# Attention over an adjacency with layer norm: fourteen instead of twelve tiles turned by DMA, the unit behind each split by three engines

## The edit

Units 6 and 15 join the queued units. A unit that is split and follows a queued one without being queued itself (`follows`) has its first half cast by ScalarE instead of GpSimd, and up to unit 28 the low pass of its second half made by VectorE (`lowV`). ScalarE's cast of a queued unit's second half stands behind the casts of that unit's X tile, and no longer behind the next unit's first tanh and exp; GpSimd's second low pass of that X tile stands behind its last pass of the D tile. Where a unit off the diagonal is followed by one on it and that by a split, turned one (`late`), its products of XL, and the sum that empties accX, come one step later. The steps of the residual (bias, mean, centring) are given to other units. The semaphore of the low passes is divided in two, one for GpSimd and one for VectorE.

```diff
...
@@ -174,7 +175,7 @@
         class Unit:
             pass
 
-        QUEUED = (4, 8, 11, 13, 17, 19, 22, 24, 26, 28, 30, 32)
+        QUEUED = (4, 6, 8, 11, 13, 15, 17, 19, 22, 24, 26, 28, 30, 32)
         places = [(a, k) for a in range(NB) for k in range(a + 1) if (a, k) != (NB - 2, NB - 2)]
         places.append((NB - 2, NB - 2))
         units = []
...
@@ -182,12 +183,17 @@
         for g, (a, k) in enumerate(places):
             t = Unit()
             t.g, t.a, t.k = g, a, k
+            t.late = False
             t.pair = k < a
             t.split = a >= 2 and (a, k) != places[-1]
             t.d = sum(o.split for o in units)
-            t.highA = g in QUEUED
-            t.dA = sum(o.highA for o in units)
+            t.follows = t.split and g - 1 in QUEUED and g not in QUEUED
+            t.highA = (1,) if g in QUEUED else (0,) if t.follows else ()
+            t.dA = sum(len(o.highA) for o in units)
             t.dP = 2 * t.d - t.dA
+            t.lowV = t.follows and g <= 28
+            t.lV = sum(o.lowV for o in units)
+            t.lP = 2 * t.d - t.lV
             t.q = sum(o.pair for o in units)
             t.queued = g in QUEUED
             t.m = sum(o.queued for o in units)
...
@@ -200,6 +206,8 @@
             t.tileX = tiles + 1
             tiles += 2 if t.pair else 1
             units.append(t)
+        for last, diagonal, first in zip(units, units[1:], units[2:]):
+            last.late = last.pair and not diagonal.pair and first.turned and first.split
         UNITS = len(units)
         STEPS = UNITS + 3
 
...
@@ -219,7 +227,7 @@
         last_add = {}
         for g in range(STEPS):
             p2, p3 = unit(g - 2), unit(g - 3)
-            if p3 is not None and p3.pair:
+            if p3 is not None and p3.pair and not p3.late:
                 p3.addX = adds
                 last_add[p3.k] = adds
                 adds += 1
...
@@ -227,6 +235,10 @@
                 p2.addD = adds
                 last_add[p2.a] = adds
                 adds += 1
+            if p3 is not None and p3.late:
+                p3.addX = adds
+                last_add[p3.k] = adds
+                adds += 1
 
         def previous_pair(t):
             return [o for o in units if o.pair and o.q == t.q - 1][0]
...
@@ -245,9 +257,9 @@
         FIRST = 2
         ROOTS = 3
         LATER = 5
-        BIAS = [7, 10, 11, 14, 15, 18, 21, 22]
-        MEAN = [9, 11, 13, 15, 17, 20, 22, 24]
-        CENTRE = [10, 14, 15, 18, 21, 22, 25, 25]
+        BIAS = [7, 9, 10, 14, 15, 18, 21, 23]
+        MEAN = [9, 12, 14, 15, 18, 20, 23, 25]
+        CENTRE = [10, 14, 15, 18, 20, 21, 25, 27]
         ORDER = [0, 1, 2, 3, 4, 5, 7, 6]
         LAST = UNITS - NB - 1
         FINISH = {LAST + 3 + n: n for n in range(6)}
...
@@ -280,7 +292,9 @@
                 if n >= RING:
                     for o in units:
                         if o.tileD == n - RING and o.split:
-                            sp.wait_ge(s_LD, 2 * o.d + 2)
+                            sp.wait_ge(s_LDP, o.lP + (1 if o.lowV else 2))
+                            if o.lowV:
+                                sp.wait_ge(s_LDV, o.lV + 1)
                         elif o.tileD == n - RING:
                             sp.wait_ge(s_aggD, o.g + 1)
                         if o.turned and o.tileX == n - RING:
...
@@ -413,21 +427,28 @@
             def parts_D(t):
                 if t.d >= 2:
                     pool.wait_ge(s_aggD, t.g - 1)
+                if t.lowV:
+                    pool.wait_ge(s_mD, 2 * t.g + 2)
+                    nc.gpsimd.tensor_copy(DH[t.d % 2][:, 2:C, :], M[slot(t.tileD)][:, 2:C, :]).then_inc(s_HDP, 1)
+                    pool.wait_ge(s_HDA, t.dA + 1)
+                    nc.gpsimd.tensor_tensor(DL[t.d % 2][:, 0:2, :], M[slot(t.tileD)][:, 0:2, :],
+                                            DH[t.d % 2][:, 0:2, :], ALU.subtract).then_inc(s_LDP, 1)
+                    return
                 for h in range(2):
                     part = slice(2 * h, 2 * h + 2)
-                    if t.queued and h == 1:
-                        low_queued(t, 1)
-                    if h == 0 or not t.highA:
+                    if h not in t.highA:
                         pool.wait_ge(s_mD, 2 * t.g + h + 1)
                         nc.gpsimd.tensor_copy(DH[t.d % 2][:, part, :], M[slot(t.tileD)][:, part, :]).then_inc(s_HDP, 1)
                     if t.queued and h == 0:
                         low_queued(t, 0)
-                    if h == 1 and t.highA:
+                    if h in t.highA:
                         pool.wait_ge(s_HDA, t.dA + 1)
                     else:
-                        pool.wait_ge(s_HDP, t.dP + h + 1)
+                        pool.wait_ge(s_HDP, t.dP + (h if not t.highA else 0) + 1)
                     nc.gpsimd.tensor_tensor(DL[t.d % 2][:, part, :], M[slot(t.tileD)][:, part, :],
-                                            DH[t.d % 2][:, part, :], ALU.subtract).then_inc(s_LD, 1)
+                                            DH[t.d % 2][:, part, :], ALU.subtract).then_inc(s_LDP, 1)
+                    if t.queued and h == 1:
+                        low_queued(t, 1)
 
             for J in range(LATER, NB):
                 sums_of_squares(J)
...
@@ -539,11 +560,11 @@
                 act.wait_ge(s_mX, 2 * t.q + h + 1)
                 nc.scalar.activation(XSH[:, part, :], M[slot(t.tileX)][:, part, :], ACT.Copy).then_inc(s_XSH, 1)
 
-            def high_D(t):
-                part = slice(2, C)
+            def high_D(t, h):
+                part = slice(2 * h, 2 * h + 2)
                 if t.d >= 2:
                     act.wait_ge(s_aggD, t.g - 1)
-                act.wait_ge(s_mD, 2 * t.g + 2)
+                act.wait_ge(s_mD, 2 * t.g + h + 1)
                 nc.scalar.activation(DH[t.d % 2][:, part, :], M[slot(t.tileD)][:, part, :], ACT.Copy).then_inc(s_HDA, 1)
 
             def mean(J):
...
@@ -573,16 +594,17 @@
                 for h in range(2):
                     if g not in FINISH or h == 0:
                         exponentials(t, h)
-                    if h == 0 and p1 is not None and p1.queued:
-                        high_D(p1)
                     if g in FINISH and h == 0:
                         exponentials(t, 1)
+                    if t.follows and h == 1:
+                        high_D(t, 0)
                     if t.queued and h == 1:
                         high_queued(t, 0)
                     if p1 is not None and p1.turned:
                         high_X(p1, h)
                     if t.queued and h == 1:
                         high_queued(t, 1)
+                        high_D(t, 1)
                     if g in PREP and g > 1 and h == 0:
                         J = PREP[g]
                         operand(J, TZ[:, 0, :])
...
@@ -793,6 +815,14 @@
                     nc.vector.tensor_tensor(XL[t.q % 2][:, k, :], TZ[:, k % 2, :], XH[t.q % 2][:, k, :],
                                             ALU.subtract).then_inc(s_LX, 1)
 
+            def low_D(t):
+                dve.wait_ge(s_HDP, t.dP + 1)
+                if t.d >= 2:
+                    dve.wait_ge(s_aggD, t.g - 1)
+                dve.wait_ge(s_mD, 2 * t.g + 2)
+                nc.vector.tensor_tensor(DL[t.d % 2][:, 2:C, :], M[slot(t.tileD)][:, 2:C, :], DH[t.d % 2][:, 2:C, :],
+                                        ALU.subtract).then_inc(s_LDV, 1)
+
             def add_X(t):
                 part = flat(acc[:, block_of(t.k), :])
                 dve.wait_ge(s_aggX, t.q + 1)
...
@@ -831,7 +861,7 @@
 
             for g in range(STEPS):
                 t, p1, p2, p3 = unit(g), unit(g - 1), unit(g - 2), unit(g - 3)
-                if p3 is not None and p3.pair and g < UNITS:
+                if p3 is not None and p3.pair and not p3.late and g < UNITS:
                     add_X(p3)
                 if g == UNITS:
                     reciprocal_of_std(slice(0, C * LATE), 1)
...
@@ -850,6 +880,8 @@
                         add_X(p2)
                     if g in FINISH and h == 0 and t.pair:
                         masked_X(t, 1)
+                    if p3 is not None and p3.late and h == 1:
+                        add_X(p3)
                     if p1 is not None and p1.turned:
                         low_X(p1, h)
                     if g in PREP and g > 1 and h == 0:
...
@@ -857,6 +889,8 @@
                         value_low(PREP[g], by_chunk(TZ[:, 1, :]))
                     if g == 0 and h == 0:
                         sums_of_squares(3)
+                if t is not None and t.lowV:
+                    low_D(t)
                 if g == 0:
                     largest_weight()
                     sums_of_squares(4)
...
@@ -988,18 +1022,20 @@
                     pe.wait_ge(s_acc, previous_close(t).addD + 1)
                 for c in range(C):
                     m = C * t.k + c
-                    if c == 2 and t.highA:
+                    if c % 2 == 0 and c // 2 in t.highA:
```

(17 more changed lines are left out.)

## The computation

```python
y = jnp.linalg.norm(x, axis=-1, keepdims=True)        # x: 4096 x 128, adj: 4096 x 4096 of 0 and 1
A = x @ x.T / (y @ y.T)
A = jnp.tanh(A * b / 8.0) * 8.0
A = jnp.exp(A) * adj
A = A / jnp.sum(A, axis=-1, keepdims=True)
x = _layernorm(x + (A @ x) @ W.T + bias)               # all in float32
```

## Where the time went without the edit

| | |
|---|---|
| time, median of 3 runs (lowest to highest) | 337.62 us (337.38 to 337.72) |
| the profiled execution: its own time, its span | 336.96 us, 335.2 us |
| TensorE, matmuls busy | 319.0 us (95%) |
| GpSimd busy | 278.4 us (83%) |
| ScalarE busy | 255.5 us (76%) |
| VectorE busy | 246.1 us (73%) |
| queue that carries the loads and the turns, share of 16 DMA engines | 79.1% |
| granted TensorE clock, mean over the span | 0.998 |
| TensorE's cosines waiting for VectorE's masks | 3.1 us in 9 waits |

### Its profile

How to read it: one execution, slowest core, us unless ns; L and a number is a source line. 1 busy time by engine, 2 the same in 40 slices (tenths; PEclk the granted TensorE clock), 3 DMA queues, 4 the chain that set the end, 5 groups by cost and what they waited for, 6 DMA issues and landing times.

```text
span 335.2 us, 4809 instructions
## 1 busy us (share of the span) xinstructions
PE 319.0 (95%) x1646; PEld 170.0 (51%) x1646; DVE 246.1 (73%) x363; ACT 255.5 (76%) x428; POOL 278.4 (83%) x200
## 2 busy tenths in 40 slices
PE   6899999999999999999999999989999999999994
PEld 5555544555455445544555554444545455464564
DVE  4999985679567685579777477686868678687776
ACT  6877696678867979678968759776869669788595
POOL 2551369978999999999999999999998969879745
PEclk9999999999999999999999999999999999999999
DMA  6999946976696499968499888869999997924006
GB/s 190 409 414 416 419 205 123 380 282 252 117 383 252 79 303 320 306 281 330 108 305 331 225 364 290 208 269 248 397 205 372 248 363 234 305 38 87 2 2 250
DMA packets 63480, 86.43 MB, mean 258 GB/s; under 512 B 51552, under 2 KB 52320, under 8 KB 55264
## 3 DMA queue, kind: packets, MB, share of 16 engines
q1 hardware_dynamic: 63312, 86.06, 79.1%
q10 hardware_dynamic: 144, 0.07, 0.1%
HBM read 71.43 MB, written 2.10 MB: 219 GB/s over the span
## 4 chain that ended last, share of the span: by engine, by line
PE 61%; ACT 11%; POOL 10%; DVE 7%; issue 4%; DMA 3%; SPq 2%; DVEq 0%
PE S L946 17%; PE accX L1022 6%; PE accX L1021 6%; PE accX L1032 6%; PE accD L1003 6%; PE accD L995 6%; PE accD L997 5%; PE TZ L968 5%; POOL DL L429 4%; ACT S L523 4%; POOL XSL L410 3%; DMA M<-in_adj 3%; DVE M L787 3%; ACT S L525 2%; ACT XH L532 2%
## 5 line engine op out<-in xcount | busy, mean ns | idle before, releaser
L429 POOL TENSOR_TENSOR DL<-M,DH 128x1024 f16<-128x1024 f32 x64 | 136.5, 2132 | 5.9 <-ACT DH L547 2.7
L523 ACT ACTIVATE S<-S,scale 128x1024 f32<-128x1024 f32 x72 | 78.4, 1089 | 52.5 <-PE S L946 51.7
L778 DVE SCALAR_TENSOR_TENSOR M<-S,M 128x1024 f32<-128x1024 f32 x56 | 68.4, 1221 | 51.0 <-ACT S L525 50.9
L787 DVE SCALAR_TENSOR_TENSOR M<-S,M 128x1024 f32<-128x1024 f32 x72 | 87.6, 1216 | 15.9 <-ACT S L525 15.1
L525 ACT ACTIVATE S<-S 128x1024 f32<-128x1024 f32 x72 | 72.6, 1008 | 2.3
L422 POOL CAST DH<-M 128x1024 f16<-128x1024 f32 x52 | 53.9, 1037 | 16.7 <-DVE M L787 16.6
L946 PE MATMUL S<-xhi 128*128 128x512 f16 x140 | 53.2, 380 | 3.3 <-DVE M L787 3.1
L410 POOL TENSOR_TENSOR XSL<-M,XSH 128x1024 f16<-128x1024 f32 x24 | 51.3, 2136 | 5.2 <-ACT XSH L540 5.0
L946 PE MATMUL S<-xlo,xhi 128*128 128x512 f16 x140 | 53.1, 379 | 0.0
L946 PE MATMUL S<-xhi,xlo 128*128 128x512 f16 x140 | 53.1, 379 | 0.0
L995 PE MATMUL accD<-DH,vH 128*128 128x512 f16 x128 | 48.5, 379 | 1.4 <-POOL DH L422 1.4
(11 more groups left out here) (128 smaller groups left out, 353.7 us busy)
## 6 DMA issues: line engine op xcount, KB each, us to landing
M<-in_adj SPq DMA_DIRECT2D x64, 1024.0 KB, 7.6
xrow<-in_x SPq DMA_DIRECT2D x8, 256.0 KB, 7.9
xT<-in_xt SPq DMA_DIRECT2D x8, 256.0 KB, 8.4
out<-xrow SPq DMA_DIRECT2D x7, 256.0 KB, 2.1
XH<-XSH SPq DMA_TRANSPOSE x12, 4.8
XL<-XSL SPq DMA_TRANSPOSE x12, 4.4
out<-xrow SPq DMA_DIRECT2D x3, 64.0 KB, 1.9
wrow<-in_wt SPq DMA_DIRECT2D x1, 64.0 KB, 3.6
```

What stands on the lines that cost most here:

```text
L429: nc.gpsimd.tensor_tensor(DL[t.d % 2][:, part, :], M[slot(t.tileD)][:, part, :], DH[t.d % 2][:, part, :], ALU.subtract).then_inc(s_LD, 1)
L523: nc.scalar.activation(half, half, ACT.Tanh, scale=scale[:, :]).then_inc(s_tanh, 1)
L778: nc.vector.scalar_tensor_tensor(tile, S[:, part, :], PSCALE, tile, ALU.mult, ALU.mult) \
L787: nc.vector.scalar_tensor_tensor(tile, S[:, part, :], PSCALE, tile, ALU.mult, ALU.mult) \
```

## Expected

The prediction took TensorE, busy for 319.0 of 335.2 us, to bound the kernel. It summed 337.6 - 3.5 (transposes) - 1.4 (GpSimd waits) + 1.0 (added waits) = 333.7 us, range 331.6 to 336.8.

## Timing with the edit

Slower: a run takes 3.4% more time than it did.

The changed kernel takes 348.94 us (348.21 to 350.35) against 337.65 us, a ratio of 1.034 (95% interval 1.031 to 1.037): 11.3 us slower. The profiled execution took 348.97 us, its span is 347.2 us.

What follows compares the result with a forecast made beforehand.

Steps and rivals of the forecast that it cites:

- TensorE bounds the kernel: Whole kernel: TensorE busy 319.0 of 335.2 us, idle nearly all in first and last stretches; its instructions and waits move the end.
- Units 6 and 15 lose their transposes: TensorE's steps for units 6 and 15: sixteen transposes fewer in each, 2 x 1.75 us, a gain of 3.5 us.
- ScalarE's casts free GpSimd: GpSimd over two units: work falls from 15.9 to 12.8 us, so half of TensorE's waits for it, 1.4 us, goes.
- VectorE's low pass and ScalarE's earlier cast add 1 us of waits: Loop of cosines, tanh, exp and masks: ScalarE's cast before the next tanh and VectorE's wait for GpSimd's cast add 1 us.
- The strongest way to the other side: Eleven split units: VectorE waits for GpSimd's cast, late masks cost 5.5 us, giving 339.6 us; slower by over 0.2% had 0.14.
- Four more transposes by DMA cost nothing: DMA queue: four more transposes fall where the DMA engines are about 70% busy, so they were charged nothing.

## Review

### Why the prediction was wrong

**The main cause.** The forecast was 333.7 us, faster than the kernel before; measured were 348.94 us, slower. The change gives VectorE eleven low passes (the subtraction that makes DL) over two tiles in SBUF at the very moment at which GpSimd starts its own pass over two tiles in SBUF, and VectorE's is held until GpSimd's is over: 3.14 us each instead of 1.23 us. In VectorE's program the next unit's masks and the sums that empty TensorE's accumulators stand behind the pass; they come late, and TensorE with them. With GpSimd made to wait until VectorE's pass had ended, and nothing else altered, the kernel took 332.84 us: 16.1 us of loss are this collision, beside 11 x (3.136 - 1.226) = 21.0 us of held time, part of which was slack. With no low pass on VectorE at all it took 331.18 us, so that the pass costs about another 1.7 us when it is not held (the runs of the two kernels overlap: 331.44 to 333.55 us and 330.79 to 332.10 us).

The page "SBUF — State Buffer" of the Trainium skill, section "SBUF: two separate sides", says that VectorE and GpSimd share one pair of ports, that this pair is locked for a whole instruction, and that this holds, among others, for VectorE's operations with two SBUF inputs against GpSimd's that read SBUF; the later one waits in full. The trace agrees in both directions: 3.136 us against 1.226 us for VectorE's pass, and the centring on GpSimd, when it comes while VectorE's pass runs, 2.02 us against 1.04 us. VectorE's masks have one input in PSUM and one in SBUF, and in the changed kernel all 128 of them took 1.21 to 1.23 us, the 100 with GpSimd busy and the 28 without.

The kernel before already held signs of both prices, on smaller tiles. VectorE's product xs<-xrow,rn, with both inputs in SBUF, took 0.69 us for 128x512; twice that, an estimated 1.4 us, would have priced the pass alone (measured 1.23 us). And its sums of squares, which read a tile of SBUF as both inputs, took from 0.28 to 1.06 us for the same 128x128: 0.28 us with GpSimd idle, 1.06 us where a GpSimd pass had begun 0.12 us earlier (VectorE's three lines, then GpSimd's):

```profile
5.67 0.69 DVE L651 TENSOR_TENSOR xs<-xrow,rn 128x512 f32<-128x512 f32 x1
6.28 0.28 DVE L683 CUSTOM_DVE_ANT_0 squares<-xrow 128x128 f32<-128x128 f32 x1
16.13 1.06 DVE L674 CUSTOM_DVE_ANT_0 squares<-xrow 128x128 f32<-128x128 f32 x1
16.01 1.04 POOL L382 TENSOR_TENSOR squaresP<-xrow 128x512 f32<-128x512 f32 x1
```

The held one ends 0.14 us after GpSimd's pass.

**Step by step.**

- *TensorE bounds the kernel, so the end moves by its instructions and its waits.* This held for the kernel before, and less closely for the experiments, where TensorE's share of the chain of waits is 44% to 76%. It does not hold in the changed kernel, where the chain runs through VectorE and GpSimd and TensorE's share of it falls from 61% to 30%, though its busy share is still 92%. That the idle time of the kernel before lies nearly all in the first and last stretches was misread: of 16.2 us, 8.0 lie before 14 us and behind 310 us.
- *Units 6 and 15 lose their transposes, worth 3.5 us.* This step failed too: the work did go, and the gain did not come. With the pass taken from VectorE, fourteen queued tiles (turned by DMA) took 331.18 us and twelve 330.19 us, so the two units cost 1.0 us instead of gaining 3.5 us. The 1.75 us of a step was read where TensorE never waits. The step behind unit 6 has only the cosines and the D products left, 12 and 12 matmuls at about 0.216 us from one to the next, 5.2 us; it took 6.1 us, and the one behind unit 15 took 7.4 us, waiting for masks and low passes. The queued unit also sends its neighbour's XL products back a step, 0.87 us in each of two places.
- *ScalarE's casts free GpSimd, worth 1.4 us.* The direction was right; with the first halves of the units behind queued ones cast by GpSimd again, the kernel took 332.32 us instead of 330.19 us, so 2.1 us, with twelve queued tiles. (The 12.8 us of work said to be left to GpSimd over two units is 15.9 - 1.04 - 2.13 = 12.7 us.)
- *The late products, those of XL moved one step later in front of a diagonal unit, were given no price.* They are the largest gain found: with twelve queued tiles, where five places have them, the kernel took 334.24 us without them instead of 330.19 us, 4.05 us. In the changed kernel only three places are left, as units 6 and 15 are queued; what they are worth there was not measured. Behind a unit on the diagonal TensorE waited for XL (1.8 us in all in the kernel before) and for masks, and 0.86 us of products put there cost 0.09 us.
- *VectorE's low pass and ScalarE's earlier cast add 1 us of waits.* This is the step that failed and turned the sign. The prediction counted the wait for the cast and left out the pass itself, held or not; the lines above show that its price alone, and what a GpSimd pass beside it does, could be read in the kernel before. Measured were 348.94 - 331.18 = 17.8 us for VectorE's part, 16.1 us of it for the collision; ScalarE's earlier cast is in every one of the experiments, and was not tried alone.
- *The strongest way to the other side: late masks behind the pass, 0.5 us in each of eleven units, 339.6 us.* It named the right place, late masks, and the wrong cause and size. It put them down to the wait for GpSimd's cast; that wait is still there, 16.0 us in eleven times, in the kernel of 332.84 us in which GpSimd waits for VectorE. The cost was 17.8 / 11 = 1.6 us a unit in the mean.
- *Four more transposes by DMA cost nothing.* No experiment tries them apart from the two queued units; no wait of TensorE in the changed kernel is put down to them.

TensorE's clock is no large part of it. The profiled execution of the changed kernel has two stretches of 3.3 us at a granted clock of 0.50 and 0.51, the lower of the two levels, behind waits of 1.36 and 2.52 us, and a mean of 0.988; the matmuls in them come about 0.43 us apart instead of 0.216 us, an estimated 3.3 us in all. But another execution with a mean of 0.998 took 348.21 us instead of 348.97 us.

What is not settled: the kernel with twelve queued tiles and no pass on VectorE is 7.4 us faster than the one before. The late products (4.05 us) and the casts (2.1 us) leave 1.2 us, which may be the moved steps of the residual, the order of GpSimd's second X pass, ScalarE's earlier cast, or that parts which hide each other do not add up. None of these was run by itself.

### What to carry to other kernels

Before a pass is split between VectorE and GpSimd, look at what each reads: two passes that each read two SBUF tiles, and that one event released, did not run side by side here, and the later one held up everything behind it on its engine. The same operation at several durations in a trace (0.28 to 1.06 us here) is a sign of it. If both are wanted, let a semaphore put first the one on whose engine the next work is waited for; here one wait turned a loss of 11 us into a gain of 5 us. And the price of work that is taken off a bound engine is to be read in the step where it lies, with the waits that step has; work can be worth nothing there, and moving work into a step that waits can be worth more than removing some.

### What the runs showed of the hardware

- VectorE's subtraction of a half-precision tile from a float32 tile in SBUF, 128 x 1024 elements, took 1.226 us in the mean while GpSimd waited, and 3.130 to 3.142 us when GpSimd's pass of 2.13 us had begun 0.07 to 0.08 us earlier; the time in which it is held is inside its duration in the profile, and VectorE counts as busy.
- GpSimd is held in the same way: a centring of 128 x 512 elements took 2.02 us when it began while VectorE's pass ran, and 1.04 us elsewhere.
- VectorE's masks, with one input in PSUM and one in SBUF, took 1.21 to 1.23 us whether GpSimd was busy or not.
